# Two cross-attention layers: rewritten from slots of one batch to slots of half a batch

### What does this kernel compute?

```python
# layer 0: ordinary attention from x to ctx, residual, layer norm
qh, kh, vh = heads(x @ Wq.T + bq), heads(ctx @ Wk.T + bk), heads(ctx @ Wv.T + bv)
attn = einsum('bhqd,bhkd->bhqk', qh, kh) / sqrt(8)
attn = where(mask == 0, -1e9, attn)
x = layernorm(x + merge(softmax(attn) @ vh) @ Wo.T + bo) * gamma + beta
# layer 1: each token looks at the rows idx-1, idx, idx+1 of its batch's ctx (idx is 0..31)
q = heads(rmsnorm(x, gamma_q) @ Wq1.T)
k, v = heads(rmsnorm(ctx, gamma_kv) @ Wk1.T), heads(rmsnorm(ctx, gamma_kv) @ Wv1.T)
w = square(relu(q @ k / sqrt(8)))              # at the three rows only
out = x + merge(w / maximum(sum(w), 1e-6) @ v) @ Wo1.T
```

### Which lines change?

A slot is now half a batch (eight heads): one matmul group of each score kind, one maximum and one exponential of 128 x 1024 over two PSUM banks, each kind with one buffer of two banks. Everything else is spread over the eight slots of a group of four batches, most of it as one instruction (or four in a row) for the four batches. The two heads of a pair sit in row halves (from partition 0 and from 64) of the stacks, and each has a matmul of its own with 51 (or 49) rows of contraction; the zeros are gone. The query and key splits are written to DRAM once each and repeated on reading. The maxima of two batches are split, transposed and put into the stack together, four batches ahead of the scores that they go into. Layer 1 selects its rows in f32 from the f32 context rows, so their split is gone. Masks and indices are turned to bf16 once and broadcast from DRAM. The diff, cut to its core:

```diff
-        q_scr = [nc.dram_tensor(f"q_scr{i}", [TERMS, D, GT], BF16).ap() for i in range(2)]
-        k_scr = [nc.dram_tensor(f"k_scr{i}", [TERMS, D, GT], BF16).ap() for i in range(2)]
...
+        q_scr = [dram(f"q_scr{i}", [3, D, GT], BF16) for i in range(2)]
+        k_scr = [dram(f"k_scr{i}", [3, D, GT], BF16) for i in range(2)]
+        keep_scr = dram("keep_scr", [B, S], BF16)
+        mrow_scr = dram("mrow_scr", [B, S], BF16)
+        idx_scr = dram("idx_scr", [B, S], BF16)
...
-        qst = [sb(f"qst{i}", [P, T, 2, GT], BF16) for i in range(NST)]
-        kst = [sb(f"kst{i}", [P, T, GT], BF16) for i in range(NST)]
...
+        qst = [sb(f"qst{i}", [P, T, GT], BF16) for i in range(3)]
+        kst = [sb(f"kst{i}", [P, T, GT], BF16) for i in range(3)]
...
-        probs = [sb(f"probs{i}", [P, CH, 4 * P]) for i in range(2)]
...
+        probs = [sb(f"probs{i}", [P, H * P]) for i in range(3)]
...
-        ps_a = [bank("ps_a0"), bank("ps_a1")]
-        ps_b = [bank("ps_b0"), bank("ps_b1")]
-        ps_tok = bank("ps_tok")
-        ps_prep = bank("ps_prep")
-        ps_l1 = bank("ps_l1")
-        ps_sel = bank("ps_sel")
...
+        ps_a = banks("ps_a", 2)
+        ps_b = banks("ps_b", 2)
+        ps_tok = banks("ps_tok", 1)
+        ps_prep = banks("ps_prep", 1)
+        ps_s = banks("ps_s", 1)
+        ps_l = banks("ps_l", 1)
...
+            def read_q(g):
+                stack_free(g)
+                p = g % 3
+                for i, (at, n) in enumerate(((0, 3), (3, 2), (5, 1))):
+                    sp.wait_ge(q_wr[i], 16 * (g + 1))
+                    for e in range(2):
+                        lo = HALF * e + HD * at
+                        sp.dma_start(qst[p][lo:lo + HD * n, :, :].rearrange("p t n -> p (t n)"),
+                                     rows_d(q_scr[g % 2], i, 1, e).to_broadcast([n, HD, T * GT])).then_inc(q_st[p], 16)
...
+            def max_rows(j):
+                g, at = j // 2, 2 * S * (j % 2)
+                sp.wait_ge(m_ok, j + 1)
+                for i in range(2):
+                    for e in range(2):
+                        row = HALF * e + M_ROW + i
+                        lo = 2 * T * i + T * e
+                        sp.dma_start(qst[g % 3][row:row + 1, :, at:at + 2 * S], mTs[j % 2][lo:lo + T, :]).then_inc(m_st[j % 2], 16)
...
-            def read_q(g, p):
-                buf = g.first % NST
-                for e in range(2):
-                    sp.dma_start(qst[buf][E_ROWS * e:E_ROWS * (e + 1), :, e, :],
-                                 head_rows(q_scr[p], e)).then_inc(q_stacked[buf], 16)
...
-                def scores_kq(c):
-                    if not cur.within(B):
-                        return
-                    p, at = (cur.first // GROUP) % NST, s * S
-                    if c == 0:
-                        pe.wait_ge(m_stacked, cur.value(32, 32))
-                    pe.wait_ge(exp_ok, cur.value(4, c - 1))
-                    for i in range(2):
-                        t = 2 * c + i
-                        last = nc.tensor.matmul(ps_b[c % 2][:, 2 * P * i:2 * P * (i + 1)],
-                                                kst[p][0:B_ROWS, t, at:at + S],
-                                                qst[p][0:B_ROWS, t, :, at:at + S], start=True, stop=True)
-                    last.then_inc(b_ps, 1)
-                def scores_qk(c):
...
-                    for h in range(4 * c, 4 * c + 4):
-                        t, e = h // 2, h % 2
-                        last = nc.tensor.matmul(ps_a[c % 2][:, (h % 4) * P:(h % 4 + 1) * P],
-                                                qst[p][0:A_ROWS, t, e, at:at + S],
-                                                kst[p][0:A_ROWS, t, at:at + S], start=True, stop=True)
-                    last.then_inc(a_ps, 1)
...
+            def scores_kq(i):
+                b, c = i // 2, i % 2
+                if not 0 <= b < B:
+                    return
+                p, at = (b // GROUP) % 3, (b % GROUP) * S
+                if c == 0:
+                    pe.wait_ge(m_st[(b // 2) % 2], 64 * (b // 4 + 1))
+                need(pe, exp_ok, i)
+                for t in range(4 * c, 4 * c + 4):
+                    for e in range(2):
+                        rows = slice(HALF * e, HALF * e + B_ROWS)
+                        last = nc.tensor.matmul(ps_b[:, 512 * e + (t % 4) * P:512 * e + (t % 4 + 1) * P],
+                                                kst[p][rows, t, at:at + S], qst[p][rows, t, at:at + S], start=True, stop=True)
+                last.then_inc(b_ps, 1)
+            def scores_qk(i):
+                b, c = i // 2, i % 2
+                if not 0 <= b < B:
+                    return
+                g = b // GROUP
+                p, at = g % 3, (b % GROUP) * S
+                if i == 0:
+                    pe.wait_ge(ones_in, 16 * 12)
+                if c == 0 and at == 0:
+                    pe.wait_ge(q_st[p], 16 * Q_READS * (g // 3 + 1))
+                    pe.wait_ge(k_st[p], 16 * K_READS * (g // 3 + 1))
+                need(pe, a_max, i)
+                for t in range(4 * c, 4 * c + 4):
+                    for e in range(2):
+                        rows = slice(HALF * e, HALF * e + A_ROWS)
+                        last = nc.tensor.matmul(ps_a[:, 512 * e + (t % 4) * P:512 * e + (t % 4 + 1) * P],
+                                                qst[p][rows, t, at:at + S], kst[p][rows, t, at:at + S], start=True, stop=True)
+                last.then_inc(a_ps, 1)
...
+            def max_rows(j):
+                pe.wait_ge(m_lo, j + 1)
+                need(pe, m_ok, j)
+                if j % 2 == 0:
+                    need(pe, prodk_ok, GROUP * (j // 2 - 2))
+                else:
+                    need(pe, prodv_ok, GROUP * (j // 2 - 2))
+                for i in range(2):
+                    last = nc.tensor.matmul(ps_l[0:4 * T, P * i:P * (i + 1)], mcat[j % 2][:, i, :, :].rearrange("p a n -> p (a n)"),
+                                            identb[:, :], start=True, stop=True)
+                last.then_inc(mT_ps, 1)
...
+            def project4(dst, srcT, w):
+                for i in range(GROUP):
+                    last = nc.tensor.matmul(dst[:, P * i:P * (i + 1)], srcT[:, P * i:P * (i + 1)], w, start=True, stop=True)
+                return last
...
-                    for j in range(3):
-                        for part in range(3):
-                            last = nc.tensor.matmul(ps_sel[:, P * j:P * (j + 1)],
-                                                    onehot[(b.first // GROUP) % 2][:, j, i * S:(i + 1) * S],
-                                                    kv3[b.first % 4][:, part, P * which:P * (which + 1)],
-                                                    start=(part == 0), stop=(part == 2))
...
+            def select(b, which):
+                g, i = b // GROUP, b % GROUP
+                bank = ps_s if i % 2 else ps_l
+                for j in range(3):
+                    last = nc.tensor.matmul(bank[:, P * j:P * (j + 1)], onehot[g % 2][:, j, S * i:S * (i + 1)],
+                                            kv1[:, b % (4 * GROUP), P * which:P * (which + 1)], start=True, stop=True)
+                return last
...
+                scores_kq(n)
+                scores_qk(n + 2 * LEAD)
...
+                if u == 0:
+                    if is_group(G - 1):
+                        values(2 * (G - 1) + 1)
+                    if is_group(G - 3):
+                        pe.wait_ge(o1_ok, 2 * (G - 2))
+                        transpose4(ps_s, o1).then_inc(o1T_ps, 1)
+                    if 0 <= 2 * G + 1 < NP:
+                        max_rows(2 * G + 1)
...
+                if u == 1:
+                    if is_group(G - 1):
+                        to_tokens(2 * (G - 1) + 1)
+                    if is_group(G - 3):
+                        pe.wait_ge(o1T_ok, G - 2)
+                        project4(ps_s, o1T, wo1T).then_inc(wo1_ps, 1)
+                    if is_group(G - 2):
+                        select_k(GROUP * (G - 2))
+                        select_k(GROUP * (G - 2) + 1)
...
-                def exps(c):
-                    if cur.within(B):
-                        act.wait_ge(b_ps, cur.value(4, c + 1))
-                        if c == 0:
-                            act.wait_ge(pv_ps, cur.value(plus=-1))
-                        act.activation(probs[cur.first % 2][:, c, :], ps_b[c % 2][:, :], ACT.Exp, scale=SCALE).then_inc(exp_ok, 1)
...
+            def exps(i):
+                b, c = i // 2, i % 2
+                if not 0 <= b < B:
+                    return
+                act.wait_ge(b_ps, i + 1)
+                if c == 0:
+                    need(act, pv_ps, (b - 3) // 2 + 1)
+                act.activation(probs[b % 3][:, 1024 * c:1024 * (c + 1)], ps_b[:, :], ACT.Exp, scale=SCALE).then_inc(exp_ok, 1)
...
-                def maxima(c):
-                    if ahead.within(B):
```

(188 more changed lines are left out.)

1201 lines of the change are left out of this document (561 added, 640 removed).

### Where does the old version spend its time?

How to read it: one execution, slowest core, us unless ns; L and a number is a source line. 1 busy time by engine, 2 the same in 40 slices (tenths; PEclk the granted TensorE clock), 3 DMA queues, 4 the chain that set the end, 5 groups by cost and what they waited for, 6 DMA issues and landing times.

```text
span 339.0 us, 8975 instructions
## 1 busy us (share of the span) xinstructions
PE 260.5 (77%) x2882; PEld 188.9 (56%) x2882; DVE 232.0 (68%) x650; ACT 205.2 (61%) x676; POOL 224.3 (66%) x461
## 2 busy tenths in 40 slices
PE   4400729889969859988878959987888989999853
PEld 1100417567648637666666737765666667777542
DVE  5120616698759839887689837985789768998653
ACT  3220317787648728776677737775777767787730
POOL 9720523689648937698559937696669966877661
PEclk9955558999989996999799987999799979999995
DMA  7567286344634273336634372518433531100101
GB/s 202 188 197 210 93 255 195 130 126 155 198 127 122 82 229 100 126 96 207 194 105 126 116 209 86 162 60 267 144 108 114 165 122 32 36 5 3 33 0 32
DMA packets 41540, 43.67 MB, mean 129 GB/s; under 512 B 4342, under 2 KB 35478, under 8 KB 40726
## 3 DMA queue, kind: packets, MB, share of 16 engines
q1 hardware_dynamic: 41350, 43.10, 41.2%
q10 hardware_dynamic: 144, 0.00, 0.0%
HBM read 27.99 MB, written 14.68 MB: 126 GB/s over the span
## 4 chain that ended last, share of the span: by engine, by line
POOL 50%; issue 26%; DMA 8%; SPq 7%; PE 5%; ACT 1%; POOLq 1%; DVE 0%; ACTq 0%
POOL onehot L490 6%; POOL rkv L530 5%; POOL rstd L465 4%; POOL kv L497 4%; POOL x L482 4%; POOL t L475 4%; POOL o1a L511 4%; POOL xb L524 3%; DMA cg<-in_ctx_dram 3%; DMA k_scr<-k 3%; POOL rk L555 2%; POOL qst L446 2%; POOL q L561 2%; DMA q_scr<-q 2%; POOL k L558 2%
## 5 line engine op out<-in xcount | busy, mean ns | idle before, releaser
L938 DVE TENSOR_REDUCE negmax<-ps_a 128x4 f32<-128x512 f32 x128 | 85.0, 668 | 16.8 <-PE ps_a L609 15.8
L805 ACT ACTIVATE probs<-ps_b 128x512 f32<-128x512 f32 x128 | 77.9, 609 | 3.2 <-PE ps_b L584 2.9
L609 PE MATMUL ps_a<-kst,qst 97*128 97x128 bf16 x512 | 55.1, 237 | 17.9 <-DMA kst<-mrow 15.4
L584 PE MATMUL ps_b<-qst,kst 99*128 99x256 bf16 x256 | 53.8, 296 | 11.8 <-DMA qst<-m_lo 11.0
L609 PEld LDWEIGHTS ps_a<-kst,qst 97*128 97x128 bf16 x512 | 41.3, 106 | 26.2 <-issue 16.9
L684 PE MATMUL ps_sel<-kv,onehot 128*128 128x128 bf16 x576 | 46.6, 231 | 2.5 <-DVE prodv L1011 2.4
L684 PEld LDWEIGHTS ps_sel<-kv,onehot 128*128 128x128 bf16 x576 | 40.9, 105 | 5.8 <-issue 3.7
L475 POOL TENSOR_TENSOR t<-t,rows_bc 128x128 f32<-128x128 f32 x32 | 14.6, 456 | 36.9 <-ACT t L899 36.9
L945 DVE TENSOR_TENSOR m_lo<-ps_a,m_hi 16x128 bf16<-16x128 f32 x32 | 8.9, 277 | 39.5 <-ACT m_hi L892 39.4
L633 PE MATMUL ps_tok<-probs,vpad 128*32 128x128 f32 x1024 | 34.6, 276 | 0.0
L584 PEld LDWEIGHTS ps_b<-qst,kst 99*128 99x128 bf16 x256 | 23.8, 106 | 17.6 <-DMA qst<-m_lo 12.9
(11 more groups left out here) (96 smaller groups left out, 636.7 us busy)
## 6 DMA issues: line engine op xcount, KB each, us to landing
qst<-q_scr SPq DMA_DIRECT2D x16, 384.0 KB
kst<-k_scr SPq DMA_DIRECT2D x16, 384.0 KB
q_scr<-q SPq DMA_DIRECT2D x8, 384.0 KB, 2.5
k_scr<-k SPq DMA_DIRECT2D x8, 384.0 KB, 3.2
xT<-in_xT_dram SPq DMA_DIRECT2D x8, 256.0 KB, 4.8
cTk<-in_ctxT_dram SPq DMA_DIRECT2D x8, 256.0 KB, 5.1
maskb<-in_mask_dram SPq DMA_DIRECT2D x8, 256.0 KB, 5.8
cg<-in_ctx_dram SPq DMA_DIRECT2D x8, 256.0 KB, 8.7
```

Source lines behind the costliest of these rows:

```text
L584: last = nc.tensor.matmul(ps_b[c % 2][:, 2 * P * i:2 * P * (i + 1)], kst[p][0:B_ROWS, t, at:at + S], qst[p][0:B_ROWS, t, :, at:at + S], st ...
L609: last = nc.tensor.matmul(ps_a[c % 2][:, (h % 4) * P:(h % 4 + 1) * P], qst[p][0:A_ROWS, t, e, at:at + S], kst[p][0:A_ROWS, t, at:at + S], ...
L805: act.activation(probs[cur.first % 2][:, c, :], ps_b[c % 2][:, :], ACT.Exp, scale=SCALE).then_inc(exp_ok, 1)
L938: nc.vector.tensor_reduce(negmax[:, 4 * c:4 * c + 4], ps_a[c % 2][:, :].rearrange("p (h k) -> p h k", h=4), AX.X, ALU.max, negate=True).th ...
```

### How long did it take before?

| | before |
|---|---|
| time, median of 3 runs | 340.11 us (338.72 to 345.45) |
| the profiled execution: its own time, its span | 340.76 us, 339.0 us |
| granted TensorE clock, mean, in parts of full speed | 0.892 |
| busy: PE, DVE, POOL, ACT | 260.5, 232.0, 224.3, 205.2 us |
| moved by DMA | 43.67 MB, 41540 packets |

### What did the forecast say?

It took the whole ring of engines, TensorE fullest, as the bound: about 199 us of TensorE work at 57 of 68 us busy is 237 us, plus 52 us start and 17 us drain and buffers, about 306 us, range 272 to 346.

### Faster or slower?

New time over old: 1.3675, so slower.

| | before | after |
|---|---|---|
| time, median | 339.42 us (335.73 to 345.45) | 462.13 us (460.17 to 465.41) |
| span of the profiled execution | 339.0 us | 459.2 us |
| ratio, after to before | | 1.3675, 95% interval 1.3523 to 1.3826 |
| granted TensorE clock, mean | 0.892 | 0.842 |
| busy: PE, DVE, ACT, POOL | 260.5, 232.0, 205.2, 224.3 us | 247.1, 192.0, 155.4, 149.5 us |

What follows compares the result with a forecast made beforehand.

Steps and rivals of the forecast that it cites:

- the scores' 109 us: TensorE's score matmuls, 55.1 + 53.8 us: with two heads side by side in row halves, both groups fall to about half.
- Selection in f32: Layer 1's selection on TensorE: 576 bf16 matmuls in 46.6 us become 192 in f32, estimated at 8 us more.
- The maxima were to fall from 85 to 77 us: VectorE's 128 maxima of 668 ns become 64 of about 1.2 us, 85 to 77 us.
- its old density, 57 of 68 us busy: TensorE outside the first 50 us: about 199 us of work stay, at 57 of 68 us busy that is 237 us.
- TensorE's total: TensorE's busy time over the whole kernel was to go from 260.48 us to about 215.
- The 54 us for the scores: Saving on TensorE if the row halves run side by side and both score groups fall to about half.
- Four batches of lead hide the DMA that feeds the maxima: Maxima going into the scores get four batches of lead instead of two, which hides the DMA that feeds them.
- 52 us of start: Time added ahead of the main work for the start, which remains a chain of transfers.
- 17 us: Time added because the four-wide instructions lengthen the drain and hold single score buffers.
- The strongest way to a slower kernel: Row halves fail to overlap and single score buffers put engines in lockstep: 54 us return, about 358 us; slower 0.18.

### Why was the prediction wrong?

It forecast 306 us (272 to 346), faster with a chance of 0.73; the kernel went from 339.4 to 462.1 us.

**What was right: the work of single lines.** It said that the two heads of a pair in row halves would overlap and halve the scores' 109 us: their two rows now add up to 56.5. Selection in f32 was to cost 8 us more: 46.6 became 57.3. The maxima were to fall from 85 to 77 us: 78.2.

**The step that failed: TensorE's remaining work was divided by its old density, 57 of 68 us busy.** That takes for granted that transfers cost nothing between start and end. In the same stretch it is now busy 35.4 of 68 us. With the stacks' reads of five groups left out it is busy 56.6 of 68 us, so the old density held but for the reads. The main cause of the measured outcome is the reading of the query and key stacks from DRAM, which the change laid on the critical path. Before, the key reads were issued two batches ahead of the slot that needs them; now a group's keys are read in slot 6 of eight and used in slot 0 of the next group, one batch ahead, and the next group's projection starts only behind that use. Preparation of one group, from projection over split, write and read to first use, is one chain; in the group that was traced it runs from 219.4 to 267.6, and these 48 us are the period of the kernel. TensorE stood still 13.2 to 14.3 us a group for the key stack, and with the waits for the maxima's rows lost 98.7 us between first and last exponential. With those reads left out the kernel took 383.0 us (one run), 79 us less, and its groups 29 to 33 us instead of 45 to 48.

The change also made these reads slow, by what looks like a saving. The terms are written to DRAM once and repeated on reading, so a stack comes in transfers of 24, 16 and 8 rows, whose outermost dimension in DRAM is three, two or one term or copy. In the standstill, in which no engine computes, the key read went from 4.0 over 3.0 to 2.1 of 16 DMA engines, at 53 to 78 GB/s. The Trainium skill has a rule for it (DMA: Bandwidth & Descriptors, "Why a DMA increments its semaphore by 16 and not by 1"): a transfer is spread over the largest number of engines, up to 16, that divides the slowest dimension larger than one on both sides. The traces agree: 3.0 and then 2.1 engines where the rule gives 3 and 2 for the two larger reads, 7.5 where it gives 8 (reads of 8 rows), 5.8 where it gives 6 (six terms in one read). Cut into reads of 8 rows, same bytes, the kernel took 406.2 us, 56 us less than with the change; in one run each it took 422.6 with six terms written out again and 480.7 with the same transfers in 1 KB pieces, so the size of the pieces was not it. Of the 56 us, 16 lie ahead of the first exponential and 41 between first and last. TensorE's waits for the key stack fell by 27 us (83.7 to 56.3), of which the read itself, from first issue to use, gave some 17 (14.2 to 14.5 us a group became 10.9 to 12.4). About ten more came from its waits for the maxima's rows, which are issued behind the query read.

**TensorE's total was mis-sized.** It was to fall from 260.5 to about 215 us, and is 247.1. The 54 us for the scores were taken as half of two rows whose instructions overlap on TensorE: counted together, both score kinds were busy 94.0 us before and 48.5 after, 45 us less, and they overlap other lines as well. The lower clock has a part in the rest (0.842 in the mean instead of 0.892; the projection of the queries took 16.5 us instead of 10.7). Without the reads of five groups the total is 235.0 us at a clock of 0.915.

**"Four batches of lead hide the DMA that feeds the maxima": wrong.** TensorE waited 11.0 us for these rows before and 30.0 after. Lead counts from the issue to the use, and the rows are issued behind the stacks' reads. With preparation eight slots earlier and both reads moved up, narrow as they were, the kernel still took 436.8 us (one run), and this wait grew to 77.1 us.

**"52 us of start" and "17 us" for drain and buffers: too small.** The first exponential starts at 83.5 us instead of 50.2, the drain takes 46.6 instead of 20.5. With reads of 8 rows the start fell to 67.6, so about 16 of its 33 us are the reads too. How the rest of the start divides between the reads that it still holds and the pipeline's depth (maxima four batches ahead, layers that work on four batches at once) stays open. The drain is not the reads': it was 47.1 us with those of five groups left out. Longer start and drain are what kept even that run at 383.0 us, 41 us above the 342.3 of the kernel before on the same chip and 77 above the forecast.

**The strongest way to a slower kernel was named wrongly**: row halves that don't overlap and lockstep through single score buffers, 358 us (306 and 54 are 360). The halves overlap, and TensorE's waits for the exponentials and the maxima in front of the scores are 1.9 and 5.5 us in all.

Open: what slack alone would give. Eight slots of it with the narrow reads gave 444.8 us and with reads of 8 rows 399.8, but the key reads still went out late, and TensorE waited 66.7 and 42.1 us for the key stack. With the reads moved up and issued by ScalarE instead of SyncE it was 395.2 us: that wait was gone, and ScalarE was held up in the issues, 5.7 us in the longest that was followed.

### What carries over to other kernels?

Before dividing work by density, follow each group's transfers from issue to first use, and count the slots between them: where preparation of the next group starts only at the use of this one, their whole chain is the period, however little the engines do. Fewer bytes can mean a slower read: look at the DMA share of a window in which only that read is in flight, and at what stands behind it in the same queue.

### What did the runs show of the hardware that was not expected?

- More engines did not mean a faster read. Reads of 8 neighbouring rows kept 7.5 engines busy at 66 GB/s, 8.8 GB/s each; reads of 48 rows kept 5.8 busy at 115 GB/s, 20 each; the narrow ones 2.1 at 53, 25 each. The Trainium skill (SBUF — State Buffer, "Door 1: The DMA port swizzle") gives four neighbouring partitions one port of about 27 GB/s; by that, 8 rows reach two, an estimate of 54 GB/s for one read and of 108 for the reads of both halves at once. The 66 that were measured lie between the two. No run here changed the rows alone, so the cause is not shown.
- An issue of SyncE that took 0.52 us took 8.68 us behind queued reads.
- TensorE's clock fell to 0.50 (1.2 GHz) in each standstill and stayed there for the work behind it: in the first stretch below it had just stood still, in the second it had been busy throughout. The projection of the queries took 1137 ns a matmul, against 757 before.

```profile
219.00:223.00 4.00, 4.00 (x42) 2.19 (x42) 2.00 (x3) 0.69 (x1) 0.00 (x0) 0.50 0.00 0
...
227.00:231.00 4.00, 3.89 (x43) 3.19 (x41) 3.47 (x7) 1.65 (x7) 1.16 (x1) 1.00 0.16 46
```
